# The last image's expert convolutions made two rows at a time from four combinations of rows

**Profiler page.** How to read it: one execution, slowest core, us unless ns; L and a number is a source line. 1 busy time by engine, 2 the same in 40 slices (tenths; PEclk the granted TensorE clock), 3 DMA queues, 4 the chain that set the end, 5 groups by cost and what they waited for, 6 DMA issues and landing times.

```text
span 1097.5 us, 20461 instructions
## 1 busy us (share of the span) xinstructions
PE 963.5 (88%) x7128; PEld 402.9 (37%) x7128; DVE 787.0 (72%) x2006; ACT 816.5 (74%) x1971; POOL 151.0 (14%) x290
## 2 busy tenths in 40 slices
PE   0679699998777899998889899988889899999998
PEld 0336333333333233344443233344444333343333
DVE  7457699996866999968554999958554899965200
ACT  0477799997776899977775899976775899943311
POOL 0000045220000352210000352200000122210000
PEclk9979989998796899999999899999999899999999
DMA  7994006903435069022430668023420600002400
GB/s 240 288 317 125 20 1 239 289 1 87 132 107 124 1 210 305 14 69 77 122 77 9 129 230 268 1 54 86 128 76 9 130 1 1 2 2 56 96 15 15
DMA packets 97828, 113.98 MB, mean 104 GB/s; under 512 B 8430, under 2 KB 93950, under 8 KB 97726
## 3 DMA queue, kind: packets, MB, share of 16 engines
q1 hardware_dynamic: 95264, 109.79, 35.6%
q10 hardware_dynamic: 2462, 2.89, 0.8%
HBM read 51.12 MB, written 48.11 MB: 90 GB/s over the span
## 4 chain that ended last, share of the span: by engine, by line
ACT 37%; PE 34%; issue 15%; DVE 10%; DMA 1%; SPq 1%; POOL 0%; DVEq 0%; ACTq 0%; POOLq 0%
ACT probs L696 26%; PE acc L1018 12%; PE work L848 6%; ACT rounded L673 5%; PE acc L917 3%; DVE probs L1287 3%; PE acc L862 2%; ACT probs L680 2%; PE acc L1012 2%; PE acc L1034 2%; PE work L876 2%; ACT factor L701 2%; PE work L906 2%; DVE rounded L1238 1%; DVE dw_y L1332 1%
## 5 line engine op out<-in xcount | busy, mean ns | idle before, releaser
L696 ACT ACTIVATE probs<-work,neg_max 128x448 f32<-128x448 f32 (+1 forms) x700 | 434.6, 648 | 13.2 <-DVE neg_max L1254 13.2
L1254 DVE TENSOR_REDUCE neg_max<-work 128x1 f32<-128x448 f32 (+1 forms) x700 | 393.5, 616 | 8.2 <-PE work L906 8.2
L917 PE MATMUL acc<-probs,rounded 128*64 128x448 f32 (+3 forms) x1600 | 336.3, 502 | 2.3 <-POOL rounded L628 2.2
L673 ACT ACTIVATE rounded<-work 128x784 int16<-128x784 f32 x288 | 226.4, 819 | 95.3 <-PE work L848 89.3
L906 PE MATMUL work<-k,q 96*64 96x448 bf16 x1372 | 248.5, 381 | 21.2 <-ACT probs L696 9.7
L628 POOL TENSOR_TENSOR rounded<-v_bias,v_factor 128x256 f32<-128x256 f32 (+1 forms) x200 | 108.1, 561 | 816.5 <-DVE v_factor L1271 816.5
L848 PE MATMUL work<-front,w_lhs 96*64 96x392 bf16 x1152 | 161.6, 370 | 61.4 <-DVE probs L1287 22.5
L1238 DVE TENSOR_SCALAR rounded<-rounded 128x784 bf16<-128x784 int16 x288 | 101.8, 360 | 127.7 <-ACT rounded L673 126.7
L906 PEld LDWEIGHTS work<-k,q 96*64 96x64 bf16 x1372 | 78.5, 109 | 284.3 <-ACT probs L696 272.7
L696 ACT ACTIVATION_READ_ACCUMULATOR probs<-work,neg_max 128x1 f32 (+1 forms) x700 | 154.3, 220 | 0.0
L1018 PE MATMUL acc<-x_hv,chosen 128*64 128x392 f32 x768 | 153.0, 497 | 0.7 <-DVE x_pad L1319 0.6
(11 more groups left out here) (193 smaller groups left out, 639.7 us busy)
## 6 DMA issues: line engine op xcount, KB each, us to landing
im2col<-parts SPq DMA_DIRECT2D x72, 609.0 KB, 7.7
front<-im2col SPq DMA_DIRECT2D x288, 152.2 KB, 2.8
x_hv<-x SPq DMA_DIRECT2D x24, 406.0 KB, 8.4
front<-x SPq DMA_DIRECT2D x8, 406.0 KB, 8.5
out<-shared SPq DMA_DIRECT2D x32, 98.0 KB, 2.2
xf<-in_x SPq DMA_DIRECT2D x6, 406.0 KB, 10.2
x_hv<-in_L_conv_w ACTq DMA_DIRECT2D x1, 2304.0 KB, 14.5
k<-in_L_conv_w ACTq DMA_DIRECT2D x1, 256.0 KB
```

What stands on the lines that cost most here:

```text
L673: act.activation(rounded[:, m % RING], ring_banks(b, "main", m), ACT.Copy).then_inc(round_done, 1)
L696: act.activation(probs[0:rows, odd, u], work[0:rows, energy_bank(t % TURN, u), 0:KEYS], ACT.Exp, bias=neg_max[0:rows, odd, u:u + 1], accum ...
L917: mm = pe.matmul(acc[C * h:C * h + C, s, 0:n], v_scaled[0:rows, odd, u, :], probs[0:rows, odd, u, at:at + n], start=(t == 0), stop=(t == N ...
L1254: dve.tensor_reduce(neg_max[0:rows, t % 2, u:u + 1], work[0:rows, energy_bank(t % TURN, u), 0:KEYS], AX.X, ALU.max, negate=True).then_inc( ...
```

**Old kernel.**

| what | value |
|---|---|
| time, median of 3 runs | 1099.91 us (1098.45 to 1100.39) |
| time of the profiled execution | 1099.43 us |
| span of the profiled execution | 1097.5 us |
| mean granted TensorE clock | 0.947 of full speed |
| busy: PE, ACT, DVE, POOL | 963.5, 816.5, 787.0, 151.0 us |
| image 3's expert convolutions alone on the chain | 1036.72 us to the end |
| PE busy from 1040 to 1090 us | 10.00 us in each 10, clock 1.00 |
| ACT, DVE busy from 1050 to 1060 us | 2.03 and 1.25 us |

**Reference program.**

```python
pooled = x.mean(axis=(2, 3))
probs = jax.nn.softmax(pooled @ router_w.T + router_b, axis=-1)
topk_vals, topk_idx = jax.lax.top_k(probs, TOP_K)              # TOP_K = 2 of 8 experts, for each image
weights = topk_vals / topk_vals.sum(axis=-1, keepdims=True)
shared = silu(bn(conv(x, shared_w, 0)))                        # 1x1, 64 -> 64
for e in range(E):
    gate = jnp.sum(weights * (topk_idx == e), axis=-1)
    h = silu(bn(conv(x, w1[e], 1)))                            # 3x3, 64 -> 128
    y = bn(conv(h, w2[e], 0))                                  # 1x1, 128 -> 64
    expert_out = expert_out + gate[:, None, None, None] * y
return shared + expert_out + x
```

**Patch.** Image 3 alone gets other expert convolutions; images 0 to 2 keep `conv`. For two output rows at 2j and 2j+1, the four input rows d0 to d3 are combined once into four planes, d0-d2, d1+d2, d2-d1 and d3-d1. Each plane is convolved along the row with three taps, by weights that are combinations of the three rows of the 3x3 weights. With the four results m0 to m3, the two output rows are m0 + (m1 + m2) and (m1 - m2) + m3; signs lie in the weights. GpSimd makes the planes from `x3` (with a halo row that a DMA brings), DMAs place two copies of each, one moved by a column, and VectorE makes the weights (`plane_weights`, with 64 rows of taps that a DMA swaps). A unit is 4 or 3 row pairs of both halves for one expert (448 or 336 columns); there are eight. Each plane takes one block of two matmuls with 128 rows, and each two planes share one block of four with 64 rows, so a unit has six blocks in four banks. ScalarE copies planes 1 and 2 out of PSUM (`copy_sum`), VectorE takes sum and difference (`mix`) and adds planes 0 and 3 out of PSUM (`row_of_pair`), ScalarE applies the activation to both rows at once (`unit_silu`). The last image's shared branch reads `x3` itself. The output chunks are 8, 6, 8 and 6 rows.

```diff
+PLANES = ((0, 2), (1, 2), (2, 1), (3, 1))
+PLANE_ORDER = (1, 2, 0, 3)
...
+UNIT_PAIRS, UNIT_AT = (4, 3, 4, 3), (0, 4, 7, 11)
...
+UNIT_ORDER = ((1,), (1, 2), (2,), (0,), (0, 3), (3,))
...
+        pool_flat = probs[:].rearrange("p a u n -> p (a u n)")
+        pair_rows = pool_flat[:, 4 * CH:4 * CH + 4 * UNIT].rearrange("p (a n) -> p a n", a=2)
+        copied = pool_flat[:, 4 * CH + 4 * UNIT:4 * CH + 6 * UNIT].rearrange("p (a n) -> p a n", a=2)
...
-        dw_y = sb("dw_y", [P, HROWS, W])
+        dw_full = sb("dw_y", [P, HROWS, PITCH])
+        dw_y = dw_full[:, :, 1:1 + W]
...
-        x3 = sb("x3", [P, 2, HROWS, PITCH])
+        x3_pad = sb("x3", [P, 2, HIN, PITCH])
+        x3 = x3_pad[:, :, 1:1 + HROWS]
+        planes = front[:].rearrange("p a n -> p (a n)")[:, 0:4 * PLANE]
+        staged = [x2_pad[:, 1:1 + HPAIRS], x2_pad[:, 1 + HPAIRS:1 + HROWS], dw_full[:, 0:HPAIRS], dw_full[:, HPAIRS:HROWS]]
+        plane_w = rounded[:].rearrange("p a h n -> p (a h n)").bitcast(F32)[:, 0:TOPK * PLW].rearrange("p (k n) -> p k n", k=TOPK)
+        swapped = rounded[:].rearrange("p a h n -> p (a h n)").bitcast(F32)[:, TOPK * PLW:TOPK * (PLW + 2 * HID)].rearrange(
+            "p (k i n) -> p k i n", k=TOPK, i=2)
...
             return img[:, r + ROWS * c:r + ROWS * c + ROWS, x:x + W]
 
+        def plane_rows(p, rows, x, r0, n):
+
+            img = planes[rows, PLANE * p + 1:PLANE * p + 1 + H // 2 * PITCH]
+            return img.rearrange("c (h r x) -> c h r x", h=2, x=PITCH)[:, :, r0:r0 + n, x:x + W]
+
+        def plane_bank(p):
+
+            return work[:, 1 + p] if p in (1, 2) else acc[:, CONV_BANK + p // 3]
+
+        def unit_of(k):
+
+            u, ex = divmod(k, TOPK)
+            return ex, UNIT_AT[u], UNIT_PAIRS[u]
+
         W1_AT = 26
         prep_jobs = 3 + 1 + 1 + 2 + 3 + 1 + 2 * E
...
+            def halo_x3(e):
+
+                sp.wait_ge(z_done, e * 2 + 2)
+                sp.dma_start(x3_pad[C:P, e % 2, 0, :], x3_pad[0:C, e % 2, HROWS, :]).then_inc(x3_halo_in, 16)
+                sp.dma_start(x3_pad[0:C, e % 2, HROWS + 1, :], x3_pad[C:P, e % 2, 1, :]).then_inc(x3_halo_in, 16)
+
+            def copy_plane(k):
+
+                sp.wait_ge(planes_made, k + 1)
+                for copy in range(2):
+                    for h in range(2):
+                        to = PLANE * PLANE_ORDER[k] + 1 - copy + HPAIRS * PITCH * h
+                        sp.dma_start(planes[C * copy:C * copy + C, to:to + HPAIRS * PITCH],
+                                     staged[k][C * h:C * h + C].rearrange("p y x -> p (y x)")).then_inc(planes_in[k // 2], 16)
+
+            def swap_taps():
+
+                sp.wait_ge(chosen_done, B * TOPK)
+                for h in range(2):
+                    sp.dma_start(swapped[C * h:C * h + C, :, 0, :],
+                                 chosen[C - C * h:P - C * h, (B - 1) % 2, :, 3 * HID:4 * HID]).then_inc(swap_in, 16)
...
+                at, n = (CH * c, CH) if e < B - 1 else (2 * UNIT_AT[c] * W, 2 * UNIT_PAIRS[c] * W)
                 for h in range(2):
-                    at = HALF * h + CH * c
-                    sp.dma_start(out_flat[e * C:e * C + C, at:at + CH], shared[C * h:C * h + C, c, :]).then_inc(out_done, 16)
+                    sp.dma_start(out_flat[e * C:e * C + C, HALF * h + at:HALF * h + at + n],
+                                 shared[C * h:C * h + C].rearrange("p s n -> p (s n)")[:, at:at + n]).then_inc(out_done, 16)
...
                 if b == B - 1:
-                    copy_x3(b)
+                    halo_x3(b)
+                    for k in range(4):
+                        copy_plane(k)
+                    swap_taps()
...
+            pool.wait_ge(x3_halo_in, 32)
+            for k, p in enumerate(PLANE_ORDER):
+                one, other = (x3_pad[:, (B - 1) % 2, y:y + HROWS - 1:2, 1:1 + W] for y in PLANES[p])
+                pool.tensor_tensor(staged[k][:, :, 1:1 + W], one, other, ALU.add if p == 1 else ALU.subtract).then_inc(planes_made, 1)
 
 
...
+            def copy_sum(k, i):
+
+                n = 2 * UNIT_PAIRS[k // TOPK] * W
+                act.wait_ge(unit_mm, NCOPY * k + i + 1)
+                if k > 0 and i == 0:
+                    act.wait_ge(mix_done, k)
+                act.activation(copied[:, i, 0:n], plane_bank(1 + i)[:, 0:n], ACT.Copy).then_inc(copy_done, 1)
+
+            def unit_silu(k):
+                ex, n, e = k % TOPK, 4 * UNIT_PAIRS[k // TOPK] * W, B - 1
+                act.wait_ge(pair_done, 2 * k + 2)
+                act.activation(pair_rows[:, k % 2, 0:n], pair_rows[:, k % 2, 0:n], ACT.Silu,
                                bias=chosen[:, e % 2, ex, AT_BIAS:AT_BIAS + 1],
                                scale=chosen[:, e % 2, ex, AT_SCALE:AT_SCALE + 1]).then_inc(silu_done, 1)
...
-            for i in range(2):
-                shared_silu(B, B - 1, i)
-            for i in range(NCONV):
-                silu(B - 1, i)
+            shared_silu(B, B - 1, 0)
+            for m in range(UNIT_BLOCKS):
+                k, n = divmod(m, BPU)
+                if n == 1 and k > 0:
+                    unit_silu(k - 1)
+                if n in (2, 3):
+                    copy_sum(k, n - 2)
+                if m == 4:
+                    shared_silu(B, B - 1, 1)
+            unit_silu(NUNITS - 1)
...
-            e = B - 1
-            shared_product(B, e, 0)
-            shared_product(B, e, 1)
-            for m in range(BLOCKS):
-                conv(e, m)
-                if m % BPP == 2 and m > BPP:
-                    w2(B, e, m // BPP - 1)
-            w2(B, e, NPAIRS - 1)
+
+            def last_shared(i):
+
+                e = B - 1
+                if i == 0:
+                    pe.wait_ge(pooled_done, e + 1)
+                ring_free(B, "shared", i)
+                out = ring_banks(B, "shared", i)
+                for k in range(2):
+                    for h in range(2):
+                        rows, n = slice(C * h, C * h + C), (k + h) % 2
+                        at = ROWS * (2 * i + n)
+                        mm = pe.matmul(out[rows, n], sh_cut[rows], x3[rows, e % 2, at:at + ROWS, 1:1 + W], start=True, stop=True)
+                mm.then_inc(sh_mm, 1)
+
+            def unit_block(m):
+
+                k, i = divmod(m, BPU)
+                ex, r0, n = unit_of(k)
+                cols = 2 * n * W
+                if m == 0:
+                    pe.wait_ge(plane_ready, 1)
+                    pe.wait_ge(planes_in[0], 8 * 16)
+                if m == 3:
+                    pe.wait_ge(silu_done, (B - 1) * NCONV)
+                    pe.wait_ge(planes_in[1], 8 * 16)
+                if i < 2 and k > 0:
+                    pe.wait_ge(copy_done, 2 * k - 1 + i)
+                if i in (3, 4) and k > 0:
+                    pe.wait_ge(pair_done, 2 * k + i - 4)
+                if len(UNIT_ORDER[i]) == 2:
+                    for h, p in enumerate(UNIT_ORDER[i]):
+                        rows = slice(C * h, C * h + C)
+                        for part in range(2):
+                            to = HID * (4 + i // 3) + C * part
+                            mm = pe.matmul(plane_bank(p)[C * part:C * part + C, 0:cols], plane_w[rows, ex, to:to + C],
+                                           plane_rows(p, rows, 2 - h, r0, n), start=(p in (2, 3)), stop=(p in (0, 1)))
+                else:
+                    p, = UNIT_ORDER[i]
+                    for part in range(2):
+                        to = HID * p + C * part
+                        mm = pe.matmul(plane_bank(p)[C * part:C * part + C, 0:cols], plane_w[:, ex, to:to + C],
+                                       plane_rows(p, slice(0, P), 0, r0, n), start=(p in (0, 1)), stop=(p in (2, 3)))
+                if i in (1, 2, 4, 5):
+                    mm.then_inc(unit_mm, 1)
+
+            def unit_w2(k):
+
+                e, (ex, _, n) = B - 1, unit_of(k)
+                pe.wait_ge(silu_done, e * NCONV + k + 1)
+                if ex == 0:
+                    pe.wait_ge(sum_done, e * NSUB + k // TOPK)
+                for h in range(2):
+                    src = pair_rows[:, k % 2, 0:4 * n * W].rearrange("p (j h r x) -> p h r j x", j=2, h=2, x=W)[:, h]
+                    mm = pe.matmul(acc[C * h:C * h + C, W2_BANK, 0:2 * n * W], chosen[:, e % 2, ex, AT_W2:AT_W2 + C], src,
+                                   start=(ex == 0), stop=(ex == 1))
+                mm.then_inc(w2_mm, 1)
+
+            last_shared(0)
+            for m in range(UNIT_BLOCKS):
+                unit_block(m)
+                if m == 4:
+                    last_shared(1)
+                if m % BPU == 3 and m > BPU:
+                    unit_w2(m // BPU - 1)
+            unit_w2(NUNITS - 1)
 
 
...
+            def plane_weights():
+
+                step = [0]
+
+                def then(*inss):
+                    for ins in inss:
+                        ins.then_inc(plane_step, 1)
+                    step[0] += len(inss)
+                    dve.wait_ge(plane_step, step[0])
+
```

(141 more changed lines are left out.)

**Forecast.** The prediction took TensorE to bound the tail before and a ScalarE-VectorE ring after: 10.7 us saved of 55.1, about 2.5 given back at the start, about 8.2 us less, so 1091.7 us, range 1087 to 1095.5.

**Effect.** Change in run time: -1.0%.

The kernel takes 1087.58 us (median, 1086.71 to 1088.20) beside 1099.18 us for the kernel before: 11.6 us less, a ratio of 0.9899 (95% interval 0.9881 to 0.9917). The span of the profiled execution is 1086.5 us, 11.0 us shorter.

A forecast was written before the change was run, and what follows sets the result against it.

The forecast's parts named there:

- the 8.2 us that were worked out: Whole kernel: 10.7 us saved in the tail less about 2.5 given back at its start, about 8.2 us less.
- the forecast's own prices: TensorE in the tail: whole block 0.68 us, split block 0.82, product 0.66; 5.0 us a unit, 40.1 for eight.
- what bounds the kernel before: Tail after the last attention and round: TensorE bounds it with image 3's expert convolutions, eight pairs taking 55.1 us.
- the preparation is ready in time: Planes and weights should be ready, made during image 2's convolutions; landing 12 us after them would give 1104 us.
- the pace of the new stage: Tail units: ScalarE and VectorE work takes 44.4 us for eight turns, more than TensorE's 40.1, saving 10.7 of 55.1.
- a ring between ScalarE and VectorE: Each tail unit: activations, copies, sum and difference, row additions take 4.9 us, 5.1 with handoffs; chunk ends add 1.3 in three.
- mean durations: Ring operations at 392 columns: ScalarE 0.68 us, VectorE 0.63; ScalarE at 784 columns 1.00.
- 2.5 us given back at the start: Tail start: ScalarE first waits for the previous image's stores (5.0 us) and nothing runs ahead, costing about 2.5 us.
- TensorE's own saving: Tail matmuls: nine blocks per unit become six, 55.1 us becomes 40.1; TensorE alone would give back 15 us.

**Why the prediction was right, and which step failed.**

The kernel became 11.6 us faster (1099.18 to 1087.58 us), within the forecast range of 1087 to 1095.5 us and close to its lower end, but more than the 8.2 us that were worked out. The time came out right, the mechanism that was to set it did not: not the new work of ScalarE and VectorE sets the pace, but TensorE. That the time still fell in the range is in part luck. With TensorE as the pace, the forecast's own prices give 15.0 us less, 1084.2 us, below the range; costs that it left out or counted too low (1.8 us in the units, 1.3 in the shared branch, 0.6 at the end, 0.2 at the start) brought the time back.

**Main cause.** TensorE sets the pace of the tail (from the first matmul of image 3's shared branch to the end), before and after, and the change takes matmul columns from it: six blocks of matmuls a unit in place of nine. From the first conv block to the last, TensorE took 54.7 us before (1036.72 to 1091.40) and 41.5 after (1036.95 to 1079.79, less 1.32 of shared branch in between): 13.2 us less. With one more whole block put into each unit, 5.2 us of matmuls, the tail grew by 5.2 us; with one more sum put into each unit on VectorE, 3.9 us of work, it grew by 0.2. In the trace of the kernel after, TensorE is busy all the time from 1042 to 1079.5 us, without a wait.

**Right: what bounds the kernel before, and that the preparation is ready in time.** The forecast said that TensorE bounds the tail of the kernel before; it is busy there 10.00 us in each 10 from 1040 to 1090 us. It also said that the planes and weights would be made while image 2's convolutions run. The last copy of a plane is issued at 1024.1 us, and none takes more than 7.1 us to land; the last weight operation starts at 1034.1 us and lasts 0.29; the first unit starts at 1036.95 without a wait.

**Wrong: the pace of the new stage.** The forecast said that a ring between ScalarE and VectorE (two copies, sum and difference, two row additions, activation) would take 5.1 us a unit, 44.4 us for eight with the operations that finish an output chunk, and so set the pace instead of TensorE. The kernel has that ring, but it is shorter. Where three more sums were put into each unit to bring it on the chain of waits, seven turns of it took 42.0 us; less the added sums that is about 31.7 us, an estimate, or 4.5 a unit where the forecast had 5.6. TensorE took 36.9 us for the same seven units without the added sums, 5.3 a unit. The slack is one of the average: a turn of 336 columns that finishes a chunk comes to 4.8 us, against TensorE's 4.6. The mis-sized term is the duration of an operation in a row of them. The forecast added mean durations: 0.63 us for 392 columns on VectorE, 0.68 on ScalarE. Following each other, VectorE starts the next sum of 448 columns after 0.54 us though each lasts 0.62, and sums of 336 columns follow each other every 0.42 us; two copies of 336 or 448 columns take 0.78 or 0.97 us together, where the forecast counted 1.36 for 392. The Trainium skill, "Vector Engine (DVE) Microarchitecture Reference", section "Measured stream behaviour on trn2", gives 1.0417 ns a column plus about 75 ns an instruction after queue overlap; an estimate by that page is 0.54 us at 448 columns, and the trace agrees with its 0.54.

**Wrong: 2.5 us given back at the start.** ScalarE does wait 5.1 us for the previous image's stores, but TensorE has a whole unit and the second half of the shared branch to do meanwhile, and its first block starts only 0.2 us later than the first conv block did before.

**Mis-sized: TensorE's own saving.** The forecast gave 15.0 us for eight units, 13.2 were measured. Most of the gap is the cost of changes between two kinds of blocks: whole ones, two matmuls with 128 rows, and split ones, four with 64. A change between them costs about 0.16 us (0.91 us for a block of 448 columns right behind such a change, 0.75 for the same columns without it). The kernel after has four such changes in a unit, for six blocks; the forecast had priced split blocks by one that was preceded by a whole block, 0.82 us for 392 columns, and averaged the other side into the whole blocks. Six blocks and the product at 0.66 us and four changes at 0.16 make 5.3 us at 392 columns, 42 us for eight units, where the forecast had 40.1; that is an estimate from these rows. With the two split blocks next to each other, which leaves two changes in a unit and all columns as they are, the tail took 2.0 us less. In the trace the weights of a block behind a change are loaded only as the block starts (load at 1060.40, first matmul at 1060.41 us), while the next block, of the same kind, has its first load 0.38 us ahead (1060.84 for 1061.22); how much of the 0.16 us that is, no run separates. The Trainium skill, "TensorEngine Tiling (Array Packing)", section "Key Properties", says that changing the tiling mode drains TensorE; the trace agrees as far as a change costs time there, 0.16 us each.

**Not in the forecast.** The shared branch of the last image takes 1.47 + 1.32 us after, 1.48 before, with 16 matmul records either way. Now that it reads `x3` itself, each half of the partitions goes to the same half of the output, so that of four pairs of an input half and an output half only two occur, where the kernel before used all four. That this makes it slower is argued from the code; no run isolates it. At the end of the tail, 6.7 us follow the last block, 6.1 before: a row addition of 0.52 us and an activation of 0.96 us in place of 0.69.

The sum of the spans: 13.2 us saved in the units, less 1.3 for the shared branch, 0.6 at the end and 0.2 at the start, makes 11.1; the span lost 11.0.

**To carry to other kernels.**

Whether a new chain between helping engines will set the pace is worked out from start to start of operations in a row, not from mean durations, and against the bottleneck's period over several units; a sum put in as a dose tells the slack at once. Where a method trades matmul columns for more kinds of blocks, count the changes between row sizes as well as the columns, and put blocks of one kind side by side. Once the bottleneck is shortened further, look again: with the split blocks together the ring was on the chain near the end.

**What the hardware showed unexpectedly.**

A change between matmuls with 128 and with 64 rows costs TensorE 0.16 us at a granted clock of 1.00 (0.91 in place of 0.75 us for a block of 448 columns), and a second block of 64 rows behind the first costs no more than a whole one (0.75 us). A float32 sum of 448 columns on VectorE lasts 0.62 us and yet lets the next start after 0.54; a ScalarE copy of 448 columns out of PSUM lasts 0.54 us and two take 0.97.
